# Keys of batch 1 split, stored and loaded ahead of its queries in a decoder layer

**Trace summary.** The page is one execution under the profiler, slowest core; times in us unless marked ns, Lnnn a source line. Parts: engine busy times, 40 slices in busy tenths (PEclk is TensorE's granted clock), DMA queues, the critical chain, the costliest instruction groups (busy, mean ns, idle before and its releaser), DMA issues.

```text
span 525.2 us, 12921 instructions
## 1 busy us (share of the span) xinstructions
PE 487.3 (93%) x4787; PEld 337.5 (64%) x4787; DVE 394.9 (75%) x712; ACT 344.5 (66%) x1042; POOL 197.7 (38%) x262
## 2 busy tenths in 40 slices
PE   6899999999879478799999999999999999999897
PEld 5688888888644233366665766765666666655676
DVE  4699999998843664788788888888788888786352
ACT  1899898998923246667677667667667666566531
POOL 3678786632022222345135244244343343112010
PEclk9999999999999856999999999999999999999999
DMA  5716412111315752674574664565665564520300
GB/s 158 230 43 143 94 31 41 22 34 27 66 30 141 202 130 67 173 190 118 145 196 103 170 177 116 163 174 125 161 159 137 150 176 100 121 70 25 82 11 20
DMA packets 68094, 59.42 MB, mean 113 GB/s; under 512 B 8064, under 2 KB 62400, under 8 KB 68032
## 3 DMA queue, kind: packets, MB, share of 16 engines
q1 hardware_dynamic: 67296, 56.50, 42.0%
q0 software_dynamic: 736, 2.10, 1.9%
HBM read 31.56 MB, written 24.64 MB: 107 GB/s over the span
## 4 chain that ended last, share of the span: by engine, by line
PE 44%; DMA 11%; ACT 4%; issue 4%; DVE 3%; SPq 3%; POOL 1%; POOLq 0%; DVEq 0%; ACTq 0%
PE bank L549 12%; PE bank L529 9%; PE bank L562 7%; PE score L578 5%; DMA o_dram<-ints 4%; PE bank L603 4%; DMA small<-o_dram 3%; DMA q_dram<-small 2%; ACT wide L833 2%; PE score L549 1%; PE bank L674 1%; DMA turned<-k_dram 1%; PE bank L624 1%; PE score L562 1%; SPq L294 1%
## 5 line engine op out<-in xcount | busy, mean ns | idle before, releaser
L833 ACT ACTIVATE wide<-bank 128x512 f32<-128x512 f32 x256 | 139.1, 597 | 53.1 <-PE bank L603 51.8
L1094 DVE TENSOR_REDUCE nmax<-score 128x4 f32<-128x1024 f32 x128 | 154.1, 1216 | 13.2 <-PE score L578 12.6
L529 PE MATMUL bank<-wide,va 128*16 128x256 f32 x1024 | 67.7, 395 | 4.3 <-issue 1.2
L578 PE MATMUL score<-turned,qs 56*128 56x256 bf16 x512 | 52.2, 283 | 8.2 <-DMA turned<-k_dram 6.4
L603 PE MATMUL bank<-qs,turned 56*128 56x256 bf16 x512 | 54.0, 277 | 3.8 <-ACT wide L833 3.3
L549 PE MATMUL bank<-small,w_gate 128*128 128x128 f32 x352 | 50.4, 286 | 4.6 <-DVE mid L1034 2.9
L549 PEld LDWEIGHTS bank<-small,w_gate 128*128 128x128 f32 x352 | 42.6, 191 | 15.2 <-DVE mid L1034 6.2
L549 PE MATMUL bank<-small,w_up 128*128 128x128 f32 x352 | 47.9, 279 | 0.0
L562 PE MATMUL bank<-w_down,mid 128*128 128x256 f32 x168 | 46.4, 398 | 1.5 <-DVE mid L1034 1.4
L1031 DVE SCALAR_TENSOR_TENSOR small<-small,bank 128x256 f32<-128x256 f32 x44 | 18.2, 414 | 39.2 <-ACT small L802 39.2
L529 PEld LDWEIGHTS bank<-wide,va 128*16 128x16 f32 x1024 | 26.4, 98 | 31.6 <-issue 15.4
(11 more groups left out here) (151 smaller groups left out, 959.6 us busy)
## 6 DMA issues: line engine op xcount, KB each, us to landing
o_dram<-ints SPq DMA_DIRECT2D x15, 512.0 KB, 4.4
turned<-k_dram SPq DMA_DIRECT2D x32, 224.0 KB
qs<-q_dram SPq DMA_DIRECT2D x32, 224.0 KB
k_dram<-small SPq DMA_DIRECT2D x16, 384.0 KB, 3.7
q_dram<-small SPq DMA_DIRECT2D x16, 384.0 KB, 3.4
small<-o_dram SPq DMA_DIRECT2D x30, 128.0 KB, 2.7
wide<-in_x SPq DMA_DIRECT2D x16, 128.0 KB
x_all<-small SPq DMA_DIRECT2D x16, 128.0 KB
```

Source lines behind the costliest of these rows:

```text
L529: last = mm(bank[6][32 * g:32 * g + 2 * DH2, s * E:(s + 1) * E], va[n % RING][:, kt, 8 * s + 4 * quad + g, :], prob2[quad][:, g, s, kt * E ...
L578: last = mm(score[k % 2][:, s, tt * E:(tt + 1) * E], qs[r][rows, k, tt * P:(tt + 1) * P], ks[r][rows, k, :], start=True, stop=True)
L833: nc.scalar.activation(prob2[quad][:, k % 4, s, :], bank[4 + s][:], ACT.Exp).then_inc(sem("prob2_ready"), 1)
L1094: v.tensor_reduce(nmax2[r].rearrange("p (s k a) -> p k s a", s=2, k=SLOTS)[:, k], score[k % 2].rearrange("p s (a t) -> p s a t", a=2), AX_ ...
```

**Old kernel.**

| what | value |
|---|---|
| median of 3 runs | 527.95 us (527.84 to 528.49) |
| the profiled execution | 527.04 us, span 525.2 us |
| mean granted TensorE clock | 0.974 of full |
| PE busy | 487.3 us (93%) |
| DVE busy | 394.9 us (75%) |
| ACT busy | 344.5 us (66%) |
| POOL busy | 197.7 us (38%) |

**Computes.**

```python
q = jnp.einsum('oc,bct->bot', Wq, target) + bq[None, :, None]
k = jnp.einsum('oc,bcs->bos', Wk, source) + bk[None, :, None]
v = jnp.einsum('oc,bcs->bos', Wv, source) + bv[None, :, None]
q = q.reshape(b, HEADS, HEAD_DIM, t)   # 16 heads of 8 rows
k = k.reshape(b, HEADS, HEAD_DIM, s)
dot = jnp.einsum('bhdt,bhds->bhts', q, k) / math.sqrt(HEAD_DIM)
mask = target_mask[:, :, :, None] * source_mask[:, :, None, :]
dot = mask * dot - (1.0 - mask) * NEG
amap = jax.nn.softmax(dot, axis=-1) * mask
out = jnp.einsum('bhts,bhds->bhdt', amap, v)
```

**Modification.** For batch 1 alone, the hi copy of the keys moves on ScalarE from slot -8 (behind the queries' hi copy) to slot -9, the mid copy from slot -7 to slot -8 (ahead of the queries' hi copy of that slot), the two subtractions on GpSimd from slots -7 and -6 to -9 and -8, the store from slot -6 to -8, and the load of `ks` from slot 4 to -7. Nothing is computed otherwise; no instruction is added or taken away.

```diff
+def k_step(slot, offset, first):
+    return 1 if slot == first else (None if due(slot, offset) == 1 else due(slot, offset))
 # sync queue
-                n = due(t, -14)
+                n = k_step(t, -14, -8)
                 if n is not None:
                     sp.wait_ge(sem("k_lo_set"), n + 1)
...
-                n = 0 if t == -12 else due(t, -4) or None
-                if n is not None:
+                n = {-12: 0, -7: 1}.get(t, due(t, -4) or None)
+                if n is not None and not (n == 1 and t == 4):
                     r = n % RING
                     at_least(sp, sem("t_full"), 16 * (n - RING + 1))
                     sp.wait_ge(sem("k_stored"), 16 * (n + 1))
 # ScalarE
+            def k_middle(n):
+                act.wait_ge(sem("k_rest_set"), n + 1)
+                nc.scalar.copy(k6[:, 3:6:2, :], kr[:].unsqueeze(1).broadcast_to([P, 2, E])).then_inc(sem("k_mid_set"), 1)
...
+                if t == -8:
+                    k_middle(1)
+
                 n = q_due(t, -11)
...
-                n = due(t, -16)
+                n = k_step(t, -16, -9)
...
                 n = due(t, -15)
-                if n is not None:
-                    act.wait_ge(sem("k_rest_set"), n + 1)
-                    nc.scalar.copy(k6[:, 3:6:2, :], ...)
+                if n is not None and n != 1:
+                    k_middle(n)
 # GpSimd
-                n = due(t, -15)
+                n = k_step(t, -15, -9)
...
-                n = due(t, -14)
+                n = k_step(t, -14, -8)
```

More of the change, by code:

```diff
@@ L871, in stage2 @@
                 n = due(t, -15)
-                if n is not None:
-                    act.wait_ge(sem("k_rest_set"), n + 1)
-                    nc.scalar.copy(k6[:, 3:6:2, :], kr[:].unsqueeze(1).broadcast_to([P, 2, E])).then_inc(sem("k_mid_set"), 1)
+                if n is not None and n != 1:
+                    k_middle(n)
             for t in range(FIRST_SLOT, LAST_SLOT + 1):
```

**Outcome.** Change in run time: -1.1%.

| what | before | changed |
|---|---|---|
| median (range, runs) | 528.22 us (527.84 to 531.32, 4) | 523.30 us (521.63 to 524.83, 4) |
| ratio to before | | 0.9893 (0.9844 to 0.9942) |
| the same again, with more runs | 526.50 us (521.92 to 529.03, 23) | 522.65 us (519.46 to 526.22, 12) |
| ratio there | | 0.9940 (0.9908 to 0.9972) |
| the profiled execution | 527.04 us, span 525.2 us | 521.63 us, span 519.8 us |

What follows compares the result with a forecast made beforehand. Batch 1's scores were held by the keys' load, with PE-bound work behind. 527.95 - 4.1 (earlier start) + 0.3 (busier queue) gives 524.1; a small share of a shorter slow stretch makes it 523.6 us, range 517.0 to 526.6.

Steps and rivals of the forecast that it cites:

- ScalarE's idle time takes the keys' copies: Stage 1 to 2: ScalarE takes the keys' hi copy at about 159.3 us, instead of idling 5.0 us; split at 162.4.
- The keys' wait disappears: Before batch 1's scores: keys' load issued at about 167 us, 11 us earlier, so TensorE's 6.4 us wait goes.
- The next to end last is the queries' load: Batch 1's start: queries' load issued at about 175.2, landing near 180.5; start 180.7 instead of 184.8 us, 4.1 us gained.
- A busier queue costs 0.3 us: Transfer queue between stages 1 and 2: being busier, it takes some 0.3 us off the 4.1 us gain.
- The way to the other side: Keys' store delays batch 0's scores and batch 1's queries over 4 us, or low clock lengthens: about 529.5 us; slower 0.07.
- The clock falls, slightly likelier than not, as before: TensorE's gap near 180.4 us: a gap of about 2 us instead of 6.4 may spare the half clock; fall held likelier.
- The estimate of 4 to 5 us: Products between 181 and 212 us: if the clock fall is spared, 4 to 5 us more gained, about 519.5 us.
- Everything behind shifts with the start: All work after batch 1's first scores, bound by PE, moves earlier with that start, by the 4.1 us gained.

Runs made afterwards that it cites:

- the changed kernel's second profile: Profile of the changed kernel run again with nothing altered, beside the kernel before on the other runs' chip; 522.65 us, ratio 0.9940.

**Why the prediction held, and which term was mis-sized.**

The main cause of the measured outcome: before, TensorE stood idle 6.4 us at 178.4 to 184.8 us for the keys of batch 1, and with the keys split and stored ahead that wait is gone. The first scores of batch 1 start 5.5 us earlier, and 3.9 to 4.9 us of that are in the medians (526.50 to 522.65 and 528.22 to 523.30 us). The clock is not the cause: with the load of the keys alone put back to its old place the profile had as much half-clock time as that of the kernel before (27.3 us up to 250 us, mean 0.974 in both), and its span was 4.2 us shorter. It adds a little: the runs of the changed kernel had a mean clock of 0.979 against 0.976, and at 2.7 us per 0.01, the slope of a straight line through 48 runs of the kernel before, that is an estimated 0.7 us.

The prediction was 523.6 us. That it fell 0.3 us from one median is partly luck: the start of batch 1 came 1.4 us earlier than its sum had it, a part of the lead was given back on the way, and the two medians of the changed kernel lie 0.7 us apart.

- **ScalarE's idle time takes the keys' copies.** Held. The hi copy started at 159.75 us and the store at 162.8; predicted 159.3 and 162.4, and stage 1 ended 0.4 us later in this profile.
- **The keys' wait disappears.** Held. That this is the cause, and not the place of the load, was shown by putting the load alone back to its old slot: 522.8 us, with TensorE waiting 0.9 us for the keys. With only the load moved 2.2 us up, and the split as before, the profile kept a wait of 2.8 us and was 2.1 us shorter in span; over ten runs the ratio was 0.9997 (0.9961 to 1.0034).
- **"The next to end last is the queries' load", so batch 1 starts at 180.7 us, 4.1 us earlier.** This step failed: another wait ended last, and the term was mis-sized by 1.4 us. The prediction left the queries' store nearly where it was, at 170.2 us, and their load at 175.2. But the keys' store took 3.5 us and not the 4.6 reckoned with, and the inputs' transfers were issued in 1.0 us instead of 1.5. So the queries' store was issued at 168.1 and their load at 173.4. The load then landed before VectorE was through, and TensorE waited 0.2 us for the row maxima. The bound was VectorE's work on batch 0; what counts of a removed wait is the distance to the next bound, and it was 5.5 us.
- **A busier queue costs 0.3 us.** Borne out in size: the first scores of batch 0 came 0.6 us later, of which 0.4 us stood already at the end of stage 1, and 0.2 us came in the load of batch 0's queries, beside the keys' store.
- **The way to the other side: the keys' store delays batch 0 and the queries of batch 1 by over 4 us, about 529.5 us.** It did not happen: batch 0 was held up by that 0.2 us, and the queries' load of batch 1 was issued 1.8 us earlier than before.
- **The clock falls, slightly likelier than not, as before.** Held in part: it fell, but 4.3 us later and for 10 instead of 24 us, and a second time at 215.5 us. The half clock from one batch's maxima to the next is worth about 4.5 us: a trace with the gap filled by 13 idle products kept the clock full and did that work in 14.3 us instead of 18.8. The estimate of 4 to 5 us was right in size. But a spared clock did not last: with the gap filled by 6 idle products and the wait kept, the clock was half in three shorter stretches (3.4, 3.4 and 6.8 us), and the kernel took 527.1 us, ratio 0.9998 (0.9962 to 1.0035).
- **Everything behind shifts with the start.** Held in the end (5.4 us of 5.5 at batch 15), but not on the way: the lead was 8.3 us at 203 and 4.1 at 223 us. It was given back in a wait of 2.4 us of VectorE for the denominators of batch 0, whose store took 5.9 us, and in the second stretch of low clock. With the inputs moved behind that store the wait went away and the kernel took 521.7 us, against 522.7; but the changed kernel's second profile had no such wait either, and the intervals overlap, so the wait's price stays open.

The Trainium skill, page "DMA: Bandwidth & Descriptors", section "Anatomy of one DMA — SWDGE (gpsimd) path", says that a wait for a semaphore is spent by the issuing sequencer before the transfer is dispatched, and not by the DMA engines. The trace agrees: before, the keys of batch 1 had been stored for some 6 us (ScalarE's next copy into their buffer was released at 171.7) when their load was issued at 178.2 us, behind the queries' load, a store and two inputs in the same queue.

What stays open: which of 3.9 and 4.9 us is the better figure for the gain, as the intervals of the two ratios overlap; and what the change would bring with the clock full to the end of the transition, which was not tried.

**What to carry to other kernels.**

When one transfer holds the first product of a stage, look in its engine's program order for idle time upstream: here 5.0 us of ScalarE's waiting held the copies that needed nothing from what it waited for. Size the gain by the next bound (here VectorE, 5.5 us away), not by the wait alone, and issue the split and the store early first: the load follows by itself once its queue is not held. Filling an idle gap of TensorE with idle products keeps the clock over the gap, but it is no gain if low stretches follow.

**What the runs showed of the hardware.**

One and the same kernel spreads by 1.5% with the granted clock. The 48 runs of the kernel before beside the experiments lie between 521.92 and 529.86 us, and go by the mean granted clock of the run:

| mean granted clock | runs | median us |
|---|---|---|
| 0.961 to 0.968 | 5 | 528.2 |
| 0.971 to 0.974 | 21 | 527.3 |
| 0.977 to 0.980 | 11 | 525.9 |
| 0.983 to 0.987 | 11 | 523.6 |

A straight line through them falls by 2.7 us per 0.01 of mean clock. Measured against that line, which is an estimate, the changed kernel lies 2.6 us lower on average, the one with the load put back 3.3 us, the one with the load alone moved 1.6 us, and the one with 6 idle products 2.3 us higher: its higher mean clock, 0.983, brought nothing.

What the half clock costs can be read from one and the same stretch of work, from the transposition of batch 0's row maxima to that of batch 1's:

| kernel | stretch, us | of it at half clock, us |
|---|---|---|
| before | 18.8 | 18.8 |
| load alone moved | 18.8 | 18.8 |
| load put back | 18.2 | 14.8 |
| changed, second profile | 17.5 | 13.4 |
| changed, first profile | 17.3 | 10.2 |
| changed, inputs of batch 6 later | 16.8 | 10.2 |
| before, 6 products in the gap | 15.9 | 3.4 |
| before, 13 products in the gap | 14.3 | 0 |

From the first row to the last a microsecond at half clock costs some 0.24 us here, and not 0.5 us, as it would if TensorE were busy without a break.

The clock has two levels in these traces, 1.00 and 0.50 (2.4 and 1.2 GHz). It fell at 180.4 us with TensorE idle since 178.4 in the kernel before, and at 184.8 us in the changed kernel, where TensorE had been busy 4.1 of the 6 us from 178 to 184 with no idle gap above 0.7 us. In the kernel before it stayed half though TensorE was busy 16.9 of the 20 us from 184 to 204:

```profile
178.00:184.00 6.00, 4.10 (x33) 2.03 (x33) 5.34 (x7) 2.41 (x5) 2.33 (x5) 1.00 0.44 109
```

```profile
184.00:204.00 20.00, 16.94 (x103) 7.22 (x103) 10.77 (x12) 9.91 (x18) 5.06 (x7) 0.50 0.36 91
```

Two lines of the timeline of before show the same four products at half and at full clock, 0.64 and 0.38 us:

```profile
188.57 0.64 PE L603 MATMUL bank<-qs,turned 56*128 56x256 bf16 x4
...
230.31 0.38 PE L603 MATMUL bank<-qs,turned 56*128 56x256 bf16 x4
```

The Trainium skill, page "TensorE: Matmul & The Clock Gate", section "What's actually happening", names two states, 1.2 and 2.4 GHz, calls the throttled one the default, which activity releases, and says that its timing varies from run to run of the same kernel. The traces agree in the two levels, and the 48 runs in the spread; the 16.9 busy us of 20 above did not release it. The same page's table of terms puts the penalty at the throttled time times the share of the clock lost. By that rule, as an estimate, the 18.8 us at half clock between the two transpositions would cost 9.4 us. Measured, they cost about 4.5 us: with the clock full TensorE was busy only 9.7 of the 14 us from 190 to 204, so it was not the bound throughout. The measurement decides.
